# Interleaving the up and down products of the chosen experts, and writing the transposed blocks from SyncE's queue

**Profile.** The page is one execution under the profiler, slowest core; times in us unless marked ns, Lnnn a source line. Parts: engine busy times, 40 slices in busy tenths (PEclk is TensorE's granted clock), DMA queues, the critical chain, the costliest instruction groups (busy, mean ns, idle before and its releaser), DMA issues.

```text
span 1151.4 us, 25095 instructions
## 1 busy us (share of the span) xinstructions
PE 1118.7 (97%) x6894; PEld 958.2 (83%) x6895; DVE 706.8 (61%) x1255; ACT 495.3 (43%) x965; POOL 461.2 (40%) x296
## 2 busy tenths in 40 slices
PE   8999999999899999999998999999999999999998
PEld 6999997788687788878786888889999998878876
DVE  6776676766667576666756676555555555444433
ACT  5356633444343443434333444432222223566664
POOL 3177588405427036180817390100000002887840
PEclk9999999999999999999998999989999999999999
DMA  7269777968779778788788885466644547667753
GB/s 206 75 216 321 281 258 231 278 208 267 208 218 279 225 233 260 239 256 273 225 245 253 249 274 171 140 173 175 165 132 132 136 129 258 205 204 229 234 162 87
DMA packets 257110, 244.94 MB, mean 213 GB/s; under 512 B 89216, under 2 KB 216448, under 8 KB 254976
## 3 DMA queue, kind: packets, MB, share of 16 engines
q1 hardware_dynamic: 217616, 160.39, 47.2%
q0 software_dynamic: 13680, 49.81, 14.6%
q10 hardware_dynamic: 25728, 33.56, 8.2%
HBM read 176.59 MB, written 67.11 MB: 212 GB/s over the span
## 4 chain that ended last, share of the span: by engine, by line
PE 74%; DMA 10%; POOL 5%; DVE 4%; issue 3%; SPq 2%; ACT 1%; POOLq 0%; DVEq 0%; ACTq 0%
PE bank L754 12%; PE bank L755 12%; PE bank L756 12%; PE bank L844 7%; PE bank L1192 6%; PE bank L1221 4%; PE bank L843 3%; DMA squares<-acc 3%; PE bank L1033 2%; PE bank L775 2%; PE bank L1170 2%; DMA FS<-squares 2%; DMA squares<-X 2%; PE bank L895 2%; POOL W L602 2%
## 5 line engine op out<-in xcount | busy, mean ns | idle before, releaser
L600 POOL TENSOR_TENSOR W<-raw,one 128x1024 fp32r<-128x1024 f32 x79 | 150.2, 1901 | 526.6 <-DVE acc L1904 241.3
L754 PE MATMUL bank<-W,RS 128*128 (+1 forms) x512 | 203.5, 397 | 10.3 <-DVE RS L1801 3.2
L1284 ACT ACTIVATE FS<-bank 128x512 f32<-128x512 f32 (+1 forms) x200 | 115.1, 575 | 208.6 <-DVE X L1832 144.9
L755 PE MATMUL bank<-W,RS 128*128 (+1 forms) x512 | 201.2, 393 | 0.0
L756 PE MATMUL bank<-W,RS 128*128 (+1 forms) x512 | 200.8, 392 | 0.0
L602 POOL TENSOR_TENSOR W<-raw,W 128x1024 fp32r<-128x1024 f32 x79 | 191.0, 2417 | 6.2
L844 PE MATMUL bank<-W,RS 128*128 x480 | 172.3, 399 | 4.6 <-DVE RS L1837 4.6
L1837 DVE TENSOR_TENSOR RS<-bank,RS 128x512 fp32r<-128x512 f32 x120 | 82.1, 684 | 96.8 <-ACT RS L1306 96.1
L754 PE MATMUL bank<-RS,W 128*128 128x256 f32 x448 | 130.0, 290 | 1.0 <-DVE RS L1801 1.0
L754 PEld LDWEIGHTS bank<-W,RS 128*128 128x128 f32 x512 | 97.2, 190 | 36.4 <-issue 14.7
L755 PE MATMUL bank<-RS,W 128*128 128x256 f32 x448 | 127.3, 284 | 0.0
(11 more groups left out here) (239 smaller groups left out, 2159.3 us busy)
## 6 DMA issues: line engine op xcount, KB each, us to landing
raw<-in_w POOLq DMA_DIRECT2D x87, 512.0 KB, 5.1
acc<-in_w SPq DMA_DIRECT2D x70, 512.0 KB, 5.5
routing<-squares SPq DMA_DIRECT2D x68, 256.0 KB, 4.0
mixes<-acc SPq DMA_DIRECT2D x16, 1024.0 KB, 6.2
W<-mixes SPq DMA_DIRECT2D x16, 1024.0 KB, 6.2
squares<-X ACTq DMA_DIRECT2D x60, 256.0 KB, 3.3
squares<-acc ACTq DMA_DIRECT2D x60, 256.0 KB, 4.7
FS<-squares SPq DMA_DIRECT2D x52, 256.0 KB, 4.1
```

The source lines that it names most:

```text
L600: pool.tensor_tensor(hi, raw[:, k, :], ones_like(PIECE), ALU.mult).then_inc(done, 1)
L754: pe.matmul(ps, ah, bh, start=(i == 0), stop=False)
L755: pe.matmul(ps, ah, bl, start=False, stop=False)
L1284: act.activation(gl[h][:, 0:n], gate_ps[h][:, 0:n], ACT.Gelu_apprx_tanh).then_inc(gelu_done, 1)
```

**Timings so far.**

- time, median of 3 runs: 1149.84 us (1147.91 to 1153.0)
- the profiled execution: time, span: 1153.0 us, 1151.4 us
- granted TensorE clock, mean: 0.991 of full speed
- TensorE matmul busy: 1118.7 us, 97%
- VectorE, ScalarE, GpSimd busy: 706.8 us (61%), 495.3 us (43%), 461.2 us (40%)
- DMA: 244.94 MB, mean 213 GB/s
- `squares` writes, ScalarE's queue: 120 of 256 KB, 3.3 and 4.7 us to land (halves 0 and 1)
- `squares` reads, SyncE's queue: 68 and 52 of 256 KB, 4.0 and 4.1 us to land

**Computes.**

```python
x = x + L0(x, cond)     # the stage that the change touches; L1, L2, L3 follow in the same way
...
def _gemma_mlp(x, gate_w, up_w, down_w):
    g = jnp.einsum('bsh,hi->bsi', x, gate_w)
    u = jnp.einsum('bsh,hi->bsi', x, up_w)
    return jnp.einsum('bsi,ih->bsh', jax.nn.gelu(g, approximate=True) * u, down_w)
...
# L0: top 2 of 8 experts per batch, weighted, plus one shared expert
w, sel = jax.lax.top_k(jax.nn.softmax(router_logits), 2)
dense_w = jnp.zeros((B, E)).at[jnp.arange(B)[:, None], sel].add(w / w.sum(-1, keepdims=True))
out = sum_e dense_w[:, e] * _gemma_mlp(x, skill_gate[e], skill_up[e], skill_down[e])
out = out + _gemma_mlp(x, shared_gate, shared_up, shared_down)
...
# L1: x @ (sum_g y[b, g] * weight[g] * mask) + bias
# L2: x @ W_base + b_base + 2 * sum_e w[b, e] * (x @ As[e]) @ Bs[e]
# L3: the argmax expert's silu(x @ wu + bu) * (x @ wg + bg), then @ wd + bd
```

**Patch.** TensorE's order within a chosen group becomes: up and gate of half 0, down of half 0 of the group two back, up and gate of half 1, down of half 1. The issue of the `squares` writes moves from ScalarE to SyncE's queue, with the same wait for the transpose, placed between the loads and the reads. ScalarE's other operations keep their order.

```diff
--- before.py
+++ after.py
@@ -415,6 +415,13 @@
             for pair in range(EARLY - 2, NU):
                 home_x(pair)
             spill(WPIECES - 1)
+            def write_square(s, p, h, at):
+
+                n = P if at.half is None else S
+                sp.wait_ge(squared, 2 * s + h + 1)
+                sp.dma_start(squares[p, h].rearrange("p (g x) -> p g x", g=4)[:, :, 0:n],
+                             square[h][:, 0:4 * n].rearrange("p (g x) -> p g x", g=4)).then_inc(square_out[h], 16)
+
             def read_hidT(s, p, h, at):
 
                 n = P if at.half is None else S
@@ -426,21 +433,27 @@
             for k in range(NSTAGE):
                 sp.wait_ge(spilled[k], 16 * WPIECES // NSTAGE)
             load_skill(S0 + 2, 0, place_at(0, 0))
+            write_square(0, 0, 0, FIRST_TWO[0])
+            write_square(0, 0, 1, FIRST_TWO[0])
             read_hidT(0, 0, 0, FIRST_TWO[0])
             load_skill(S0 + 3, 1, place_at(0, 1))
+            write_square(1, 1, 0, FIRST_TWO[1])
             read_hidT(0, 0, 1, FIRST_TWO[0])
+            write_square(1, 1, 1, FIRST_TWO[1])
             read_hidT(1, 1, 0, FIRST_TWO[1])
             with sp.Fori(0, NMIXED0) as m:
                 for k in range(BODY):
                     s, p = 2 + BODY * m + k, k % 2
                     at, before = place_at(m, k), place_at(m, k - 1)
                     load_skill(S0 + s + 2, p, place_at(m, k + 2))
+                    write_square(s, p, 0, at)
                     read_hidT(s - 1, 1 - p, 1, before)
                     if k < HALVES[0] + 1:
                         load_mixed0(m, 0, ((0, 1), (2,), (3,), (4,), (5,))[k], S0 + BODY * m)
                     elif HALVES[0] + 3 <= k < HALVES[0] + 8:
                         load_mixed0(m, 1, ((0, 1), (2,), (3,), (4,), (5,))[k - HALVES[0] - 3],
                                     S0 + BODY * m + HALVES[0] + 3)
+                    write_square(s, p, 1, at)
                     read_hidT(s, p, 0, at)
                     if place_at(m, k - 2).half != 0:
                         store_chosen(S0 + s - 2, p, place_at(m, k - 2))
@@ -457,11 +470,15 @@
                              x3out.rearrange("p (t d) -> p t d", t=2)).then_inc(x3_stored, 16)
 
             load_late(0, (0,))
+            write_square(NR0 - 2, 0, 0, LAST_TWO[0])
             read_hidT(NR0 - 3, 1, 1, place(NR0 - 3))
+            write_square(NR0 - 2, 0, 1, LAST_TWO[0])
             read_hidT(NR0 - 2, 0, 0, LAST_TWO[0])
             load_late(0, (1,))
             store_chosen(S1 - 4, 0, place(NR0 - 4))
+            write_square(NR0 - 1, 1, 0, LAST_TWO[1])
             read_hidT(NR0 - 2, 0, 1, LAST_TWO[0])
+            write_square(NR0 - 1, 1, 1, LAST_TWO[1])
             read_hidT(NR0 - 1, 1, 0, LAST_TWO[1])
             read_hidT(NR0 - 1, 1, 1, LAST_TWO[1])
             store_chosen(S1 - 3, 1, place(NR0 - 3))
@@ -956,12 +973,11 @@
                         up_gate(g, p, h, e, 2 * g + h, xset=1)
                     else:
                         up_gate_mixed(g, at, h)
-                if s > 1:
-                    before = load_expert_at(s - 2)
-                for h in range(2):
                     if s == 0:
                         down_shared(g - 2, 2 + h)
                     elif s > 1:
+                        if h == 0:
+                            before = load_expert_at(s - 2)
                         down_chosen(s - 2, h, before)
 
             def group(g, p, n=3, e=None, before=None, xset=1):
@@ -1290,13 +1306,6 @@
                     act.wait_ge(down_done, n2 - 1)
                 act.activation(hh[h], turn_ps[h][:, :], ACT.Copy).then_inc(hh_done, 1)
 
-            def write_square(s, p, h, at):
-
-                n = P if at.half is None else S
-                act.wait_ge(squared, 2 * s + h + 1)
-                act.dma_start(squares[p, h].rearrange("p (g x) -> p g x", g=4)[:, :, 0:n],
-                             square[h][:, 0:4 * n].rearrange("p (g x) -> p g x", g=4)).then_inc(square_out[h], 16)
-
             def hidden_hi_chosen(s, p, h, at):
 
                 act.wait_ge(hidT_in[p][h], 8 * (s - p) + 16)
@@ -1365,13 +1374,10 @@
                         split_x(g + 1 + k, k, xset=0)
                 else:
                     split_x(g + 1, 1 - p, free=2 * g, mixed=after_at.half is not None)
-                write_square(s, p, 0, at)
                 gelu(1, 2 * g + 1, n=n, squares=None if isinstance(s, int) and s == 0 else 2 * s)
                 if before_at is not None:
-                    hidden_hi_chosen(s - 1, 1 - p, 0, before_at)
-                write_square(s, p, 1, at)
-                if before_at is not None:
-                    hidden_hi_chosen(s - 1, 1 - p, 1, before_at)
+                    for h in range(2):
+                        hidden_hi_chosen(s - 1, 1 - p, h, before_at)
 
             def group(g, p, n=3, after=1, xset=1):
                 gelu(0, 2 * g, first=n < 1)
```

**Forecast.** TensorE was taken as the bound, busy 496.92 of 510.00 us, leaving only 13.1 us idle to win. Eight places at 0.5 us each gave 4 us, so 1146 us was expected, between 1137 and 1160.

**Effect.** New time over old: 1.0125, so slower.

The kernel takes 1164.85 us (median of 11 runs, 1155.29 to 1170.25) where the kernel before takes 1149.84 us in the same comparison (median of 11): a ratio of 1.0125, 95% interval 1.0098 to 1.0151. It is slower by over 0.5%, and the time lies above the range of the prediction.

What follows compares the result with a forecast made beforehand.

Steps and rivals of the forecast that it cites:

- eight places: Around the eight half groups of the chosen-expert stage, where the next group's split or a down product comes late.
- The gain that was forecast: Half 1's write about 1.8 us earlier, its products 1.4 us later: net 0.4 us, credited as 0.5 us per place.
- ScalarE was not blocked less: At the eight half groups, ScalarE less often blocked was to help raise the net 0.4 us to 0.5 us each.
- The rival: SyncE's shared queue: a loop outgrows 8.25 us, some 20 groups lose 0.6 us each, 1162 us; slower by over 0.5%: 0.23.
- lost room: Half 0's DRAM round trip loses a half's up product, 2.7 us, but had more to spare in undisturbed groups.

Runs made afterwards that it cites:

- the deciding kernel: Kernel before, with ScalarE's writes waiting for SyncE's turn and SyncE also issuing a 512-byte DMA at each of 136 places: 1161.76 us, ratio 1.0138.

**Why the prediction was wrong.**

The prediction was 1146 us, a little faster, with a range of 1137 to 1160; measured are 1164.85 us, a ratio of 1.0125. Two steps failed: a gain was counted at eight places that existed at one, and the DMA issues that SyncE takes over stood in the sum at nothing.

**The main cause is SyncE's added DMA issues.** Moving the 136 writes of the transposed blocks to SyncE's queue, with TensorE's order untouched, gave a ratio of 1.0124, all of the loss. With the writes left in ScalarE's queue, but each waiting for its turn in SyncE's order, the ratio was 1.0011; with that and a DMA of 512 bytes issued by SyncE at each of the 136 places it was 1.0138. So neither the order of waits nor the bytes in a common queue is needed, and 136 more issues by SyncE, about 0.3 us each in the trace, are enough. The sum of the prediction had no term for these issues. SyncE already issued the loads, the reads and the stores of every group of 8.25 us. How 136 issues of 0.3 us, some 41 us of SyncE's time, become 14 to 16 us at the end (the medians less those of the kernel before) is not settled: they may count as SyncE's time or as entries of its queue, each small DMA also had an address to work out, and the profiled execution of the deciding kernel was its fastest. On top of TensorE's new order the moved writes add less, about half a per cent (1.0072 to 1.0125).

The Trainium skill, page "DMA: Bandwidth & Descriptors", section "Issuing engines are not separate DMA queues", says that spreading issues over engines saves only sequencer time, "which is usually small relative to the DMA itself". The runs fit the first part: with 136 more issues by SyncE the loss was the same whether the blocks' bytes went by its queue or by ScalarE's (1.0124 and 1.0138). The second part is true of one DMA, 0.3 us of issue for some 3 to 5 us to land, but not of the kernel, which lost 1.2% to what comes with the issues.

**The gain that was forecast had one instance.** The prediction took one place, where ScalarE issued half 1's write 1.8 us after its transpose because it had been waiting for a read, and credited a part of it to all eight half groups, 4 us. Over the whole trace of before, just one of the 136 writes was issued more than 0.5 us after its transpose. This is the step of the sum that failed: the delay was real and rare. After the change the writes were issued later, 0.40 and 0.37 us after the transposes on average (0.04 and 0.07 before), behind the other work of SyncE's queue.

**ScalarE was not blocked less.** The prediction counted on that at each of the eight places. ScalarE's 136.8 us of waiting for the transposes vanished, as forecast, but between 220 and 740 us its waits for the reads of the blocks rose from 98.3 to 192.5 us and GELU's waits for TensorE from 8.2 to 89.2; in all it waited 302.7 us before and 310.1 after.

**The rival was right in direction and nearly in price, and wrong in mechanism.** The prediction's way to a loss was that with one queue half 1's read would stand behind the next group's write and close a loop within one group, for 1162 us; that 1162 lies near the measured time is luck. With the reads of the kernel before made to wait at exactly those places the ratio was 1.0014, within noise: the wait costs nothing clear of noise by itself. With the writes moved and half 1's read put ahead of the write, which should have cured it, the ratio rose to 1.0367; by the trace, writes now stood behind loads and reads in a queue that waited for landings (153.7 us for 42.2), and went out 2.41 us (half 0) and 1.34 us (half 1) late.

**TensorE's order was priced at nothing but lost room, and it costs by itself.** With the order alone changed, the writes left with ScalarE, the ratio was 1.0072; with the new order in the full groups alone 1.0057, around the half groups alone 1.0021 (not clear of noise). Two causes were looked at. A block of 64-column products among 128-column ones costs TensorE 0.25 or 0.35 us of idle on the way in and 0.39 us on the way out, and the new order doubles the blocks: by the starts of the matmuls 0.8 us more for each of 8 half groups, 6.4 us in all. The Trainium skill, page "TensorEngine Tiling (Array Packing)", section "Key Properties", has the rule: "Changing tiling mode (not just tile) drains the TensorE". The idle times of the trace agree with it. The prediction left this term out. But the runs put a net price of about 2.5 us on it (1.0021 when added, 0.0024 when taken from the whole change, neither clear of noise), so most of it seems to have taken the place of waiting. The greater part of the order's loss, that in the full groups, would fit the loss of room that the prediction named for half 0 (2.7 us less between its up and its down products) and then waved away for undisturbed groups; that it is this was not tested.

**The parts do not add.** Order alone costs 0.72% and the writes alone 1.24%, together 1.25%. Taking the order back from the whole change wins nothing; taking the writes back wins half a per cent. Why they overlap was not looked into.

**What to carry to other kernels.**

Before moving DMA issues to a less busy-looking engine, count what that engine's queue already issues in one period, and test the move with tiny DMAs: they show the price of the issues apart from that of the bytes. A wait that looks bad at one place of a trace is worth what it costs over all places, so count how often it occurs before multiplying. Products of one tile width belong in one block, as every crossing to another width leaves TensorE idle, though here other waiting hid the most of it.

**What the runs showed of the hardware.**

- 136 more DMAs of 512 bytes in SyncE's queue, in a stage where each group of 8.25 us already had five or six issues there, cost 1.27 points (1.0011 to 1.0138), as much as the 136 writes of blocks (120 of 256 KB, 16 of 128 KB) moved there cost (1.0124).
- Entering a block of 64-column products costs 0.25 us of idle after a down product and 0.35 us after an up product, leaving it 0.39 us, each within 0.01 us, at 30 of the 32 crossings before and 56 of the 64 after; the others were longer.
- Semaphore waits added to SyncE's queue, two for each group, cost nothing clear of noise (1.0014, 0.9987 to 1.0042).
- A queue can lengthen a kernel without being full: with the small DMAs SyncE's instructions took 328 of 520 us, without them 267.
